# Gathering a convolution's edge rows on ScalarE, and adding their halo product once a group

## The edit

ScalarE drains the whole bank itself: after the inner rows of block i it copies the 32 edge rows, with the bias, to partitions 32i to 32i+31 of a new tile `rims`, which has two halves for alternating groups. VectorE adds `edge_acc` to all 128 partitions of a half once per group, at the end of its turn. GpSimd stores the edge rows of group g-2 in turn g: those of blocks 0 and 1 after the cast of block 0, those of blocks 2 and 3 after the cast of block 1. Before the first result of a group ScalarE waits until the eight stores of the group two before have landed. The activation that copied `edge_acc` to `rest` and its biases are gone.

```diff
...
@@ -359,11 +359,13 @@
                 pool.wait_ge(done, count)
                 pool.reg_add(count, count, 1)
 
-            def store_edges(dst, i, fixed=None):
-                awaited(edge_ready, edge_count, fixed)
-                for e, row in ((0, 0), (1, ROWS - 1)):
-                    pool.dma_start(dram_rows(out, dst + i * ROWS + row, 1),
-                                   results[INNER + e * C:INNER + (e + 1) * C, i]).then_inc(edge_stored[i], 16)
+            def store_rims(dst, m, blocks_of):
+
+                for i in blocks_of:
+                    for e, row in ((0, 0), (1, ROWS - 1)):
+                        start = i * EDGES + e * C
+                        pool.dma_start(dram_rows(out, dst + i * ROWS + row, 1), rims[start:start + C, m]
+                                       ).then_inc(rims_stored[m], 16)
 
             def ends(i, fixed=None):
 
@@ -375,32 +377,39 @@
                 nc.gpsimd.tensor_copy(hs[:, m, :, 0:W + 2:W + 1], hs[:, m, :, 2:W:W - 3]).then_inc(halo_ends_ready, 1)
 
             pool.wait_ge(half_ready, 1)
-            block_count, edge_count = pool.alloc_register("block_count"), pool.alloc_register("edge_count")
+            block_count, rims_count = pool.alloc_register("block_count"), pool.alloc_register("rims_count")
             halo_count = pool.alloc_register("halo_count")
             pool.reg_mov(block_count, 1)
-            pool.reg_mov(edge_count, 1)
+            pool.reg_mov(rims_count, 1)
             pool.reg_mov(halo_count, 1)
 
-            def turn(g, m, edges=True, last=False, deviation_of=None):
+            def turn(g, m, rims_before=True, last=False, deviation_of=None):
 
                 def fixed(ready):
                     return ready if last else None
 
-                if edges:
-                    dst = first_row(pool, g - 1, "store_at")
-                for i in range(QUAD):
-                    if edges:
-                        store_edges(dst, i, fixed((g - 1) * QUAD + i + 1))
+                if rims_before:
+                    dst = first_row(pool, g - 2, "store_at")
+                for i in range(QUAD):
                     ends(i, fixed(g * QUAD + i + 1))
-                    if i == 1 and deviation_of is not None:
-                        inverse_deviation(deviation_of)
+                    if i == 0 and rims_before:
+                        awaited(rims_ready, rims_count, fixed(g - 1))
+                        store_rims(dst, m, (0, 1))
+                    if i == 1:
+                        if deviation_of is not None:
+                            inverse_deviation(deviation_of)
+                        if rims_before:
+                            store_rims(dst, m, (2, 3))
                 if not last:
                     halo_ends(1 - m)
 
             def sample(s, first=False, last=False):
                 g = s * GROUPS
-                turn(g, 0, edges=not first)
-                with pool.Fori(0, (GROUPS - 2 if last else GROUPS - 4) // 2) as q:
+                turn(g, 0, rims_before=not first)
+                if first:
+                    turn(g + 1, 1, rims_before=False)
+                    turn(g + 2, 0)
+                with pool.Fori(1 if first else 0, (GROUPS - 2 if last else GROUPS - 4) // 2) as q:
                     turn(g + q * 2 + 1, 1)
                     turn(g + q * 2 + 2, 0)
                 if not last:
@@ -414,8 +423,9 @@
             with pool.Fori(1, B - 1) as s:
                 sample(s)
             sample(B - 1, last=True)
-            for i in range(QUAD):
-                store_edges(first_row(pool, ALL_GROUPS - 1, "store_at"), i, (ALL_GROUPS - 1) * QUAD + i + 1)
+            for g in (ALL_GROUPS - 2, ALL_GROUPS - 1):
+                pool.wait_ge(rims_ready, g + 1)
+                store_rims(first_row(pool, g, "store_at"), g % 2, range(QUAD))
 
         @block.tensor
         def _(pe):
@@ -440,7 +450,7 @@
                 g = s * GROUPS + q
                 pe.wait_ge(halo_ends_ready, g + 1)
                 if used_bank:
-                    pe.wait_ge(rest_ready, g - 1)
+                    pe.wait_ge(rims_ready, g - 1)
                 if fresh_taps:
                     pe.wait_ge(t_wide_ready, s + 1)
                 for k in range(KW):
@@ -455,7 +465,6 @@
                 n = (s * GROUPS + q) * QUAD + i
                 pe.wait_ge(ends_ready, n + 1)
                 if not fresh_banks:
-                    pe.wait_ge(y_ready, n - QUAD + 1)
                     pe.wait_ge(edge_ready, n - QUAD + 1)
                 for k in range(KW):
                     if fresh_weights:
@@ -547,21 +556,17 @@
                 act.activation(hs[:, m, HI, 1:W + 1], halo[:, m], ACT.Identity,
                                bias=neg_mean[:, bass.ds(s, 1)]).then_inc(halo_hi_ready, 1)
 
-            def edge_rest(s, g, m, reused=True, fixed=False):
-
-                if reused:
-                    act.wait_ge(edge_ready, (g - 1) * QUAD)
-                awaited(edge_conv_done, edge_conv_count, 1, g + 1 if fixed else None)
-                act.activation(rest[:, m], edge_acc[:, m, :], ACT.Identity,
-                               bias=rest_bias[:, bass.ds(s, 1)]).then_inc(rest_ready, 1)
-
-            def result(s, g, i, first=False, fixed=False):
-
+            def result(s, g, m, i, first=False, reused=True, fixed=False):
+
+                if i == 0 and reused:
+                    act.wait_ge(rims_stored[m], (g // 2) * (2 * QUAD * 16))
                 if not first:
                     act.wait_ge(y_stored[i], 16 * g)
                 awaited(conv_done, conv_count, 1, g * QUAD + i + 1 if fixed else None)
                 act.activation(results[0:INNER, i], acc[0:INNER, i, :], ACT.Identity,
                                bias=out_bias[0:INNER, bass.ds(s, 1)]).then_inc(y_ready, 1)
+                act.activation(rims[i * EDGES:(i + 1) * EDGES, m], acc[INNER:P, i, :], ACT.Identity,
+                               bias=out_bias[INNER:P, bass.ds(s, 1)]).then_inc(edge_ready, 1)
 
             def exponentials(s):
                 act.wait_ge(logits_ready, s + 1)
@@ -573,11 +578,10 @@
                 at = ring_start(act, g)
                 before = s if before is None else before
                 fixed = not halo_next
-                edge_rest(before, g - 1, 1 - m, reused and not first, fixed)
                 if sums:
                     exponentials(s + 1)
                 for i in range(QUAD):
-                    result(before, g - 1, i, first, fixed)
+                    result(before, g - 1, 1 - m, i, first, reused and not first, fixed)
                     high(s, at, i)
                     if i == 2 and halo_next:
                         if after is not None:
...
@@ -649,14 +650,11 @@
                                          hs[:, m, HI, 1:W + 1].bitcast(F32), ALU.add, ALU.subtract
                                          ).then_inc(halo_lo_ready, 1)
 
-            def edges(g, m, i, first=False):
-
-                dve.wait_ge(conv_done, g * QUAD + i + 1)
-                dve.wait_ge(rest_ready, g + 1)
-                if not first:
-                    dve.wait_ge(edge_stored[i], 2 * 16 * g)
-                dve.tensor_tensor(results[INNER:P, i], acc[INNER:P, i, :], rest[i * EDGES:(i + 1) * EDGES, m],
-                                  ALU.add).then_inc(edge_ready, 1)
+            def complete_rims(g, m):
+
+                dve.wait_ge(edge_ready, (g + 1) * QUAD)
+                dve.wait_ge(edge_conv_done, g + 1)
+                dve.tensor_tensor(rims[:, m], rims[:, m], edge_acc[:, m, :], ALU.add).then_inc(rims_ready, 1)
 
             def block_stats(g, q, at, i, bulk=False):
 
...
@@ -779,12 +773,12 @@
                 if stats_of is not None:
                     at_ahead = ring_start(dve, g + AHEAD, "ring_ahead")
                 for i in range(QUAD):
-                    edges(g - 1, 1 - m, i)
                     low(s, g, at, i)
                     if tasks[i] is not None:
                         tasks[i]()
                     if stats_of is not None:
                         block_stats(g + AHEAD, stats_of, at_ahead, i)
+                complete_rims(g - 1, 1 - m)
                 halo_low(s, g + 1, 1 - m)
 
             def first_turn(s, next_sample=True):
...
```

More of the change, by code:

```diff
@@ L66, in conv_kernel @@
         hs = sb("hs", [P, 2, 2, W + 2], F32R)
-        rest = sb("rest", [P, 2, W])
+        rims = sb("rims", [P, 2, W])
         results = sb("results", [P, QUAD, W])
@@ L105, in conv_kernel @@
         out_bias = few(B)
-        rest_bias = few(B)
         deviation = few(3)
@@ L153, in conv_kernel @@
         y_stored = [sem(f"y_stored{i}") for i in range(QUAD)]
-        edge_stored = [sem(f"edge_stored{i}") for i in range(QUAD)]
+        rims_stored = [sem(f"rims_stored{m}") for m in range(2)]
         taps_loaded = sem("taps_loaded")
@@ L173, in conv_kernel @@
         fc_in_ready = sem("fc_in_ready")
-        biases_ready = sem("biases_ready")
+        bias_ready = sem("bias_ready")
```

(40 more changed lines are left out.)

## What the kernel has to compute

```python
def _L0_conv_ref(x, w_experts, bias, fc_w, fc_b):
    pooled = x.mean(axis=(2, 3))
    routing = jax.nn.softmax(pooled @ fc_w.T + fc_b, axis=1)
    kernels = jnp.einsum('bn,noihw->boihw', routing, w_experts)
    xp = jnp.pad(x, ((0, 0), (0, 0), (1, 1), (1, 1)), mode='reflect')
    out = jax.vmap(conv_one)(xp, kernels)      # 3x3, one kernel set per sample
    return out + bias[None, :, None, None]
...
x = x + _L0_conv_ref(_gn(x), ...)              # _gn: GroupNorm, 8 groups
```

## Where the time went without the edit

| what | value |
|---|---|
| median of 3 runs | 2841.45 us (2840.2 to 2846.63) |
| profiled execution | 2845.84 us, its span 2844.1 us |
| TensorE matmul busy | 2724.6 us, 96% |
| VectorE busy | 2449.2 us, 86% |
| ScalarE busy | 1666.2 us, 59% |
| GpSimd busy | 1258.9 us, 44% |
| VectorE edge additions (L658) | 1024 of 697 ns |
| ScalarE results (L563) | 1024 of 683 ns |
| GpSimd edge stores (L365) | 2048 issues of 485 ns, 32 KB each |

### Profiler output for the unedited kernel

One profiled execution on the slowest core, in us unless ns is written; L12 is line 12 of the kernel. 1 busy time (PEld: TensorE's weight loads), 2 busy tenths in 40 slices (PEclk: granted clock), 3 DMA queues, 4 the chain that ended last, 5 costly groups with the idle time before them and its releaser, 6 DMA issues.

```text
span 2844.1 us, 65953 instructions
## 1 busy us (share of the span) xinstructions
PE 2724.6 (96%) x11682; PEld 2191.4 (77%) x11682; DVE 2449.2 (86%) x4055; ACT 1666.2 (59%) x2593; POOL 1258.9 (44%) x3355
## 2 busy tenths in 40 slices
PE   1899999999999999999999999999999999999999
PEld 1687877878788787887878778787887878878887
DVE  5989889898888989889898898988889898898765
ACT  0565666656566565656656556565665656556665
POOL 0344444444444444444444444444444444444444
PEclk9999999999999999999999999999999999999999
DMA  9777777777777777777777777777777777777444
GB/s 244 207 232 206 232 212 224 226 206 230 208 227 222 211 230 202 233 215 217 229 204 231 208 227 227 205 229 208 228 220 214 228 204 234 216 219 226 134 124 118
DMA packets 370523, 605.54 MB, mean 213 GB/s; under 512 B 75408, under 2 KB 75424, under 8 KB 370432
## 3 DMA queue, kind: packets, MB, share of 16 engines
q1 hardware_dynamic: 300320, 529.17, 63.4%
q0 software_dynamic: 65792, 67.69, 8.8%
q10 hardware_dynamic: 4320, 7.87, 1.2%
HBM read 335.99 MB, written 268.44 MB: 213 GB/s over the span
## 4 chain that ended last, share of the span: by engine, by line
PE 79%; DVE 10%; issue 5%; DMA 2%; ACT 1%; DVEq 1%; SPq 0%; ACTq 0%; POOL 0%; POOLq 0%
PE acc L464 64%; PE edge_acc L448 15%; DVE stats L665 3%; DVE results L658 2%; DMA blocks<-x_dram 2%; DVE xs L642 2%; ACT xs L530 1%; DVE t_wide L747 1%; DVE small L758 0%; DVE hs L648 0%; SPq L241 0%; DVE numbers L706 0%; PE small L425 0%; DVEq L642 0%; DVE w_lo L769 0%
## 5 line engine op out<-in xcount | busy, mean ns | idle before, releaser
L464 PE MATMUL acc<-xs,w_hi 128*128 128x512 f32 x6144 | 1976.8, 395 | 36.9 <-DVE w_lo L769 24.1
L365 POOL DMA_DIRECT2D out_dram<-results x2048 | 993.4, 485 | 1468.3 <-DVE results L658 1207.2
L464 PEld LDWEIGHTS acc<-xs,w_hi 128*128 128x128 f32 x6144 | 1157.7, 188 | 313.7 <-DVE w_lo L769 30.3
L464 PE MATMUL acc<-xs,w_lo 128*128 128x512 f32 x3072 | 1214.1, 395 | 0.0
L563 ACT ACTIVATE results<-acc,numbers 96x512 f32<-96x512 f32 x1024 | 699.7, 683 | 837.4 <-PE acc L464 835.4
L642 DVE SCALAR_TENSOR_TENSOR xs<-blocks,numbers,xs 128x512 fp32r<-128x512 f32 x1024 | 771.1, 753 | 199.2 <-ACT xs L530 174.5
L658 DVE TENSOR_TENSOR results<-acc,rest 32x512 f32<-32x512 f32 x1024 | 713.7, 697 | 137.6 <-PE acc L464 102.5
L530 ACT ACTIVATE xs<-blocks,numbers 128x512 fp32r (+1 forms) x1024 | 729.3, 713 | 0.0
L665 DVE BATCH_NORM_STATS2 stats<-blocks (+2 forms) x1024 | 697.2, 686 | 13.3 <-DMA blocks<-x_dram 8.0
L464 PEld LDWEIGHTS acc<-xs,w_lo 128*128 128x128 f32 x3072 | 580.0, 189 | 132.9
L448 PE MATMUL edge_acc<-hs,t_wide 128*128 128x512 f32 x2304 | 582.6, 397 | 4.5 <-DVE t_wide L747 4.5
(11 more groups left out here) (77 smaller groups left out, 232.4 us busy)
## 6 DMA issues: line engine op xcount, KB each, us to landing
blocks<-x_dram SPq DMA_DIRECT2D x994, 256.0 KB, 3.8
out_dram<-results SPq DMA_DIRECT2D x1024, 192.0 KB, 3.2
out_dram<-results POOLq DMA_DIRECT2D x2048, 32.0 KB, 2.8
halo<-x_dram SPq DMA_DIRECT2D x480, 128.0 KB, 3.2
blocks<-x_dram ACTq DMA_DIRECT2D x30, 256.0 KB, 12.4
halo<-x_dram SPq DMA_DIRECT2D x128, 32.0 KB, 2.4
results<-selections_dram POOLq DMA_DIRECT2D x1, 216.0 KB, 5.9
consts<-constants_dram POOLq DMA_DIRECT2D x1, 195.0 KB, 8.3
```

The lines of the kernel that those rows point to most:

```text
L365: pool.dma_start(dram_rows(out, dst + i * ROWS + row, 1), results[INNER + e * C:INNER + (e + 1) * C, i]).then_inc(edge_stored[i], 16)
L464: mm = pe.matmul(acc[:, i, :], (w_hi, w_lo)[w][:, k, :], xs[:, part, i, k:k + W], start=k == 0 and w == HI and part == HI, stop=k == KW - ...
```

## Expected

The prediction took the closed loop as the bound: 11.9 us per group, 1.5 over TensorE's 10.4, some 380 us in 254 groups; 2841 + 380, less some 40 of swallowed idle time, about 3180 us, range 3070 to 3280.

## Measured

Change in run time: +30.6%.

The changed kernel takes 3711.41 us against 2842.05 us before: ratio 1.3058, 95% interval 1.3034 to 1.3083, which is 869 us slower. The forecast had 3180 us (3070 to 3280).

A forecast was written before the change was run, and what follows sets the result against it.

The forecast's parts named there:

- the loop sets the period: First result to first result, through casts, eight edge stores and their landing: 12.1 us, taken as 11.9, a lower bound per group.
- the price of issuing eight stores: GpSimd's edge stores: each starts 0.74 us after the one before, 5.9 us to the last one's end, less 0.5.
- From result to edge copy and on to the high part: ScalarE's steps in the loop: result to next activation 0.59 us, and the same again for the edge copy.
- The landing with its wait: End of the loop: an edge store takes 2.8 us from issue to landing.
- the relief of VectorE: VectorE loses four 0.7 us additions per group, gets one back; most of 36.9 us idle before main matmuls should go.
- The tail: End of the kernel: eight stores are issued instead of two, 4.5 us more.
- the other side: Stores issue and land faster, loop stays below 10.4 us; 36.9 us less, 6 us more tail, about 2810 us; faster 0.09.

## Afterwards

### Why the prediction was wrong in size and right in cause

The main cause of the measured 869 us is a loop through three engines and the DMA that the change closed, and that takes 14.2 us where TensorE needs 10.4 us per group. ScalarE may not drain the first block of a group until all eight edge stores of the group two before have landed; GpSimd issues those stores behind the casts of the current group; and the casts stand behind VectorE's low part and ScalarE's high part, which ScalarE makes after the first result of the group before. In 245 of 254 groups the first result started 0.24 us after the eighth of these stores had landed. With the wait split, so that each block waits for its own two stores, counted on a semaphore of their own, the kernel took 2890 us and not 3711, and a group 10.45 us again away from the sample boundaries.

- **The forecast that the loop sets the period** held. It followed the loop from one first result to the next and added up the steps, to 12.1 us. Two runs moved the time by changing a step: with the edge copy behind the high part, 0.83 us left the loop and the kernel took 3491 us, 220 us less (256 x 0.83 is 212); with a larger descriptor scratch it took 3213 us.
- **The step that failed is the price of issuing eight stores.** The forecast took 0.74 us from one to the next, from a trace where GpSimd issued them two by two over the whole group, and 5.4 us from the first one's start to the eighth's. (By its own figure that is too long: seven steps of 0.74 make 5.2.) It measured 7.2 us, because the eighth store started 3.4 us after the seventh (median; 2.2 to 4.4). In all 256 groups it started 0.39 us after the seventh had landed, so a landing stood inside the burst that the forecast did not have. With 1024 bytes of descriptor scratch in place of 256 the gap was 0.59 us in most groups, first to eighth 4.2 us and the loop 12.0 us. So the missing term was this stall, 498 us by that run, most of the 531 us between 3180 and 3711. The Trainium skill, DMA: Bandwidth & Descriptors, section SWDGE vs HWDGE vs iDMA, says that GpSimd's descriptors are written into rings held in a reserved part of SBUF. The run with the larger scratch agrees as far as it goes: the gap of over 3 us is 0.59 us with it. That this scratch is the room of those rings is a reading; no row shows it.
- **Smaller terms were off and cancelled**, so that the 3180 us lie near the 3213 us that the loop costs without the stall is in part luck. From result to edge copy and on to the high part were 0.71 us each, where 0.59 had been read between a result and a high part. Stores in a burst were 0.59 us apart and not 0.74. The landing with its wait took 3.2 us in the changed kernel and 3.7 with the larger scratch (medians), and not 2.8. The Trainium skill, Perfetto Trace Analysis, section Per-instruction lifecycle: what the profiler-reported window actually captures, warns that a DMA instruction's slice leaves out the movement of the data. The trace agrees: 0.49 us of slice, 2.9 us to landing.
- **That the relief of VectorE would be worth some 37 us without the loop**, which with its tail gave about 2810 us, was half the story. The 36.9 us of idle time ahead of the main matmuls did go: 0.3 us were left with the split waits. But that kernel still took 2890 us, 1.7% more than before, though VectorE's busy share was 65% and not 86%. The copies stand ahead of ScalarE's high parts, so VectorE gets each block later, and what stands behind these blocks in its program (the next sample's mean, and the spread halo taps) reaches TensorE late: 60 us of waits at the boundaries, where there had been 1, and a granted clock of 0.85 in one such stretch of 20 us. With the high part ahead of the copy as well, the waits fell to 21 us and the kernel took 2822 us, 0.8% or some 24 us less than before. VectorE was less busy in both; what counted was when its inputs came.
- **The tail** from the last matmul to the end of the span was 4.5 us before and 10.4 us in the changed kernel, 5.9 us more. The forecast was 4.5 us more, and 6 us in its sum for the other side. Without the stall it was 8.6 us with the larger scratch alone and 8.8 us with the split waits as well, about the 4.5 us more.

What stays open is why the eighth store waits for the seventh to land. It takes the small scratch: with 1024 bytes the wait is gone. It also takes something that the split waits removed, for with the same 256 bytes they show no such gap, with most stores 0.74 us apart. In GpSimd's program that edit changed only the semaphores on which the stores count, and in both kernels, but for one group, the stores of the group before had landed when a burst began. So it may be that eight stores on one semaphore make GpSimd wait; no run has the separate semaphores with the one wait for all eight, so this is not shown. What the wait for all eight costs without the stall is known better: about 326 us, from 3213 us to 2887 us, both with the larger scratch.

### What to carry to other kernels

Before work is taken off a busy engine, follow each new "buffer is free again" wait back through the programs of the engines, in their order, until it comes back to itself; the sum of that circle, landing included, is a floor for the period, whatever the busy shares say. Let a wait cover only the piece that the next instruction overwrites: here eight stores in one count cost 821 us against two, 326 us of it without the stall of the eighth store. Take the price of a burst from a burst: a spacing read from stores in pairs missed a stall of 3.4 us per group. And put what another engine waits for ahead of what only frees a buffer: one order of two ScalarE instructions was worth 64.5 us even without the loop.

### What was not expected of the hardware

- In a burst of eight 32 KB stores from GpSimd, all counted on one semaphore and with 256 bytes of descriptor scratch per partition, the eighth started 0.39 us after the seventh had landed, in all 256 groups, which put it 2.2 to 4.4 us behind the seventh. With 1024 bytes it was 0.59 us behind in two thirds of the groups and 1.3 us in the others. With 256 bytes and a semaphore for each two stores the same burst had no such gap, and most of its stores were 0.74 us apart.
- The eighth store took longer to land when it came close behind the others: 3.4 us from its start to its landing with the larger scratch, 2.9 us where it came alone after the stall (medians).
